# Self-attention scores in 64x64 quarters of the array, projected queries in 64-row tiles

### Which function is being tuned?

```python
def _L0_xattn_ref(x1, x2, Wq, Wkv, Wo, bo):            # HEADS = 16, DIM_HEAD = 64
    q = x1 @ Wq
    k, v = jnp.split(x2 @ Wkv, 2, axis=-1)
    q, k, v = map(_split_heads, (q, k, v))
    attn = jax.nn.softmax(jnp.einsum('bhid,bhjd->bhij', q, k) * SCALE, axis=-1)
    out = jnp.einsum('bhij,bhjd->bhid', attn, v)
    return out.transpose(0, 2, 1, 3).reshape(b, l, h * d) @ Wo + bo

def _L0_attn_ref(x, Wq, Wk, Wv, ln_gamma, ln_beta):    # 16 heads of 16
    dist_w = jnp.abs(idx[None, :] - idx[:, None]) / s
    q = (x @ Wq.T).reshape(b, s, h, d)
    k = (x @ Wk.T).reshape(b, s, h, d)
    v = (x @ Wv.T).reshape(b, s, h, d)
    attn = jnp.einsum('bqhd,bkhd->bhqk', q, k) * scale * dist_w
    attn = jax.nn.softmax(attn, axis=-1)
    out = jnp.einsum('bhqk,bkhd->bqhd', attn, v).reshape(b, s, e)
    return layernorm(out) * ln_gamma + ln_beta

x = x + _L0_xattn_ref(_layernorm(x), ctx_1024, ...)
x = x + _L0_attn_ref(_layernorm(x), ...)
x = x + _L0_ffn_ref(_layernorm(x), ...)
```

### Which lines change?

- `AS`: `kd` becomes a block diagonal of four heads over 64 partitions, twice (partitions 0 to 63 and 64 to 127). The contraction goes over 64 partitions. A matmul is a 64x64 quarter with 256 columns instead of 128 rows x 64 with 512 columns; the four matmuls in a row go to the four quarters and to two banks. Both banks are filled at the second of the two events, 24 matmuls at once (before, 6 at each event).
- `qp`: the queries' halves are kept apart (`qs_hi`, `qs_lo`), two heads over the 128 partitions. A product is three matmuls of 64 rows x 128 (before: two of 128 rows, which gave the low x low product as well), and the two heads of a pair alternate between the upper and lower 64 rows and between two banks. The pair is done at its second event, 12 matmuls at once (before, 4 at each event).
- `q`: ScalarE and VectorE each move 128 partitions in one instruction, before 64 partitions in each of two.
- The key weights take half of their former place, with one load for each quarter instead of two.
- ScalarE and VectorE empty the two banks of a pair one behind the other. All lists of events are in a new order; the set of events is the same but for `("qp", 5, 1)`, which moves from the start of the next iteration (there `("qp", 1, 1)`) to the end of its own.

```diff
 ORDER = [
...
-    ("S", 12), ("PH", 9), ("AS", 0, 0), ("DT", 8), ("LX", 1), ("PL", 9), ("EX", 11), ("EX", 12), ("AS", 0, 1),
...
+    ("PH", 7), ("PL", 7), ("S", 10), ("F3", 3), ("DT", 6), ("DT", 7), ("S", 11), ("S", 12), ("AS", 0, 0), ("X1a",),
+    ("EX", 10), ("nH", "X"), ("nL", "X"), ("PH", 8), ("EX", 11), ("PL", 8), ("PH", 9), ("PL", 9), ("AS", 0, 1),
...
+PAIR_EVENTS = {"qp": 2, "AS": 2}
+
+def banks_filled(e):
+    return (0, 2)[e[-1] % 2] if e[0] in PAIR_EVENTS else 1
...
 def release_event(e):
 
+    if e[0] in PAIR_EVENTS:
+        return e[:-1] + (e[-1] | 1,)
     return {"S": ("EX",) + e[1:], "F4": ("F4b",) + e[1:2]}.get(e[0], e)
...
-        wk_hi, wk_lo = sb("wk_hi", [P, HX, D], F16), sb("wk_lo", [P, HX, D], F16)
+        wk_hi, wk_lo = sb("wk_hi", [P, HX // 2, D], F16), sb("wk_lo", [P, HX // 2, D], F16)
...
-        qs = sb("qs", [P, 2, QH, GT], F16)
+        qs_hi, qs_lo = sb("qs_hi", [P, 2, 2, GT], F16), sb("qs_lo", [P, 2, 2, GT], F16)
...
-        kd = sb("kd", [P, 8, 2, KD, GT], F16)
+        kd = sb("kd", [P, 4, 2, KD, GT], F16)
...
-                for half in range(2):
-                    sp.dma_start(wk_st[w][64 * half:64 * half + 64, :],
-                                 wkT[c:c + 256, :].rearrange("(h e) d -> e h d", e=EX)).then_inc(wk_in[w], 16)
+                sp.dma_start(wk_st[w].rearrange("p (h d) -> p h d", d=D),
+                             wkT[c:c + 256, :].rearrange("(h p) d -> p h d", p=P)).then_inc(wk_in[w], 16)
...
                         for h in range(8):
                             r = slice(E2 * h, E2 * h + E2)
-                            sp.dma_start(kd[r, h], k2[r]).then_inc(kd_in, 16)
+                            sp.dma_start(kd[r, h % 4], k2[r]).then_inc(kd_in, 16)
...
                     elif k == "q":
                         par = e[1] % 2
-                        for pr in range(2):
-                            r = slice(64 * pr, 64 * pr + 64)
-                            last = act.activation(qs[r, par, pr::2, :], two(bank[r, :]), ACT.Copy, scale=EX ** -0.5)
-                        last.then_inc(hi_ready, 1)
+                        act.activation(qs_hi[:, par], two(bank[:]), ACT.Copy, scale=EX ** -0.5).then_inc(hi_ready, 1)
                     elif k == "qp":
-                        act.activation(qp_hi[:, e[1] % 2, :, :, e[2], :], bank[:].rearrange("p (k b q) -> p k b q", k=KD, b=GB),
-                                       ACT.Copy).then_inc(hi_ready, 1)
+                        w, h = e[1:]
+                        if h % 2:
+                            for g in (h - 1, h):
+                                act.activation(qp_hi[:, w % 2, :, :, g, :], ps[it.bank(("qp", w, g))][:].rearrange("p (k b q) -> p k b q", k=KD, b=GB),
+                                               ACT.Copy).then_inc(hi_ready, 1)
...
-                        for pr in range(2):
-                            r, o = slice(64 * pr, 64 * pr + 64), slice(64 - 64 * pr, 128 - 64 * pr)
-                            last = dve.scalar_tensor_tensor(qs[o, par, pr::2, :], two(bank[r, :]), EX ** -0.5, qs[r, par, pr::2, :],
-                                                            ALU.mult, ALU.subtract)
-                        last.then_inc(moved_d, 1)
+                        dve.scalar_tensor_tensor(qs_lo[:, par], two(bank[:]), EX ** -0.5, qs_hi[:, par], ALU.mult, ALU.subtract).then_inc(moved_d, 1)
...
                     elif k == "qp":
                         w, h = e[1:]
+                        if h % 2 == 0:
+
+                            pe.sem_inc(pe_passed, 1)
+                            continue
...
                         for m in range(KD):
-                            for j, wk in enumerate((wk_hi, wk_lo)):
-
-                                last = pe.matmul(bank[:, m * GT:(m + 1) * GT], wk[:, (w % 4) * QH + h, m * P:(m + 1) * P],
-                                                 qs[:, w % 2, h, :], start=(j == 0), stop=(j == 1))
+                            for j, (wk, qa) in enumerate(((wk_hi, qs_hi), (wk_hi, qs_lo), (wk_lo, qs_hi))):
+                                for pr in range(2):
+                                    r, o = slice(64 * pr, 64 * pr + 64), ps[it.bank(("qp", w, h - 1 + pr))]
+                                    last = pe.matmul(o[:, m * GT:(m + 1) * GT], wk[r, (w % 4) * 2 + h // 2, m * P:(m + 1) * P],
+                                                     qa[r, w % 2, h // 2, :], start=(j == 0), stop=(j == 2))
...
                     elif k == "AS":
                         t, m = e[1:]
                         if m == 0:
+
+                            pe.sem_inc(pe_passed, 1)
+                            continue
+                        if t == 0:
+                            pe.sem_inc(pe_passed, 1)
                             whole(("Aq",))
                             pe.wait_ge(kd_in, 128 * i)
-                        for j, (qa, ka) in enumerate(((q2_hi, kd_hi), (q2_hi, kd_lo), (q2_lo, kd_hi))):
-                            for b2 in range(2):
-                                b = 2 * t + b2
-                                last = pe.matmul(bank[64 * b2:64 * b2 + 64, :], qa[:, m, b * S:(b + 1) * S],
-                                                 ka[:, :, m, b * S:(b + 1) * S], start=(j == 0), stop=(j == 2))
+                        pe.sem_inc(pe_passed, 1)
+                        for m in range(2):
+                            for j, (qa, ka) in enumerate(((q2_hi, kd_hi), (q2_hi, kd_lo), (q2_lo, kd_hi))):
+                                for r in range(2):
+                                    half, o = slice(64 * r, 64 * r + 64), ps[it.bank(("AS", t, r))]
+                                    for b2 in range(2):
+                                        b = 2 * t + b2
+                                        last = pe.matmul(o[64 * b2:64 * b2 + 64, m * 256:(m + 1) * 256], qa[half, m, b * S:(b + 1) * S],
+                                                         ka[half, :, m, b * S:(b + 1) * S], start=(j == 0), stop=(j == 2))
```

More of the change, by code:

```diff
@@ L242, in n_full @@
 def n_full(e):
-    return int(e[0] in BANKED)
+    return int(e[0] in BANKED and banks_filled(e) > 0)
 def n_pair(e):
-    return int(e[0] in PAIRED)
+    return banks_filled(e) if e[0] in PAIRED else 0
 def n_moved_d(e):
-    return int(e[0] in BANKED and not freed_by_act(e))
+    return banks_filled(e) if e[0] in BANKED and not freed_by_act(e) else 0
 def n_moved_a(e):
@@ L428, in program @@
         wq_st = stg.rearrange("p (k e) -> p k e", k=KD)
-        wk_st = [o[:, r].rearrange("p a b -> p (a b)").bitcast(F32) for o in (o_hi, o_lo) for r in range(2)]
+        wk_st = [o[:, r].rearrange("p a b -> p (a b)").bitcast(F32)[:, 0:2 * D] for o in (o_hi, o_lo) for r in range(2)]
         ps = [st.enter_context(nc.psum_tensor(f"bank{i}", [P, 512], F32)) for i in range(NBANK)]
@@ L462, in program @@
         nT_in = [sem("nT_in0"), sem("nT_in1")]
-        out_in, dve_passed = sem("out_in"), sem("dve_passed")
+        out_in, dve_passed, pe_passed = sem("out_in"), sem("dve_passed"), sem("pe_passed")
         block = st.enter_context(nc.Block())
@@ L722, in body @@
                         bank = ps[it.bank(e)]
-                    if k in PAIRED:
+                    if k in PAIRED and banks_filled(e):
                         act.wait_ge(full, it.thru(n_full, e))
@@ L730, in body @@
                         w = e[1]
-                        act.wait_ge(wk_in[w], 32)
-                        act.activation(wk_hi[:, QH * w:QH * w + QH, :].rearrange("p a b -> p (a b)"), wk_st[w], ACT.Copy).then_inc(wk_high, 1)
+                        act.wait_ge(wk_in[w], 16)
+                        act.activation(wk_hi[:, 2 * w:2 * w + 2, :].rearrange("p a b -> p (a b)"), wk_st[w], ACT.Copy).then_inc(wk_high, 1)
                     elif k == "C0":
@@ L880, in body @@
                     elif k == "WK":
-                        h = slice(QH * e[1], QH * e[1] + QH)
+                        h = slice(2 * e[1], 2 * e[1] + 2)
                         dve.wait_ge(wk_high, e[1] + 1)
@@ L900, in body @@
                         dve.wait_ge(hi_ready, it.thru(n_pair, e))
-                        for pr in range(2):
-                            r, o = slice(64 * pr, 64 * pr + 64), slice(64 - 64 * pr, 128 - 64 * pr)
-                            last = dve.scalar_tensor_tensor(qs[o, par, pr::2, :], two(bank[r, :]), EX ** -0.5, qs[r, par, pr::2, :],
-                                                            ALU.mult, ALU.subtract)
-                        last.then_inc(moved_d, 1)
-                    elif k == "qp":
-                        d = (slice(None), e[1] % 2, slice(None), slice(None), e[2], slice(None))
-                        low(qp_lo[d], bank[:].rearrange("p (k b q) -> p k b q", k=KD, b=GB), qp_hi[d]).then_inc(moved_d, 1)
+                        dve.scalar_tensor_tensor(qs_lo[:, par], two(bank[:]), EX ** -0.5, qs_hi[:, par], ALU.mult, ALU.subtract).then_inc(moved_d, 1)
+                    elif k == "qp":
```

(22 more changed lines are left out.)

### Where does the old version spend its time?

One profiled execution on the slowest core, in us unless ns is written; L12 is line 12 of the kernel. 1 busy time (PEld: TensorE's weight loads), 2 busy tenths in 40 slices (PEclk: granted clock), 3 DMA queues, 4 the chain that ended last, 5 costly groups with the idle time before them and its releaser, 6 DMA issues.

```text
span 1438.5 us, 43300 instructions
## 1 busy us (share of the span) xinstructions
PE 1328.5 (92%) x14340; PEld 1142.4 (79%) x14340; DVE 1192.1 (83%) x2479; ACT 1153.4 (80%) x2620; POOL 1051.9 (73%) x1274
## 2 busy tenths in 40 slices
PE   2989999999999999999999999999999999998613
PEld 1878788888888888888888888888888888887412
DVE  5767989898888989898888989888998989886634
ACT  4887788888888988888889888888889888876322
POOL 2767887878697887869688787969698787867130
PEclk9999999999999999999999999999999999999865
DMA  7574836555574646556474546556464645556121
GB/s 187 121 171 92 167 79 128 119 109 130 103 152 91 130 104 135 117 110 131 97 148 105 117 111 129 121 110 141 93 134 116 124 109 119 116 90 111 23 51 30
DMA packets 480961, 164.47 MB, mean 114 GB/s; under 512 B 427024, under 2 KB 478352, under 8 KB 480912
## 3 DMA queue, kind: packets, MB, share of 16 engines
q1 hardware_dynamic: 480912, 163.83, 54.7%
HBM read 50.51 MB, written 4.19 MB: 38 GB/s over the span
## 4 chain that ended last, share of the span: by engine, by line
PE 79%; DMA 5%; DVE 5%; ACT 4%; POOL 4%; issue 2%; SPq 2%; POOLq 0%; DVEq 0%; ACTq 0%
PE bank L1083 54%; PE bank L1120 7%; PE bank L1158 5%; PE bank L1220 3%; PE bank L1197 3%; DMA pT<-prob 2%; PE bank L1227 2%; PE bank L1233 2%; PE bank L1208 1%; PE bank L1186 1%; DMA o_lo<-in_wkT 1%; DVE cv L987 1%; ACT E L786 1%; POOL prob L667 1%; SPq L571 1%
## 5 line engine op out<-in xcount | busy, mean ns | idle before, releaser
L667 POOL TENSOR_TENSOR prob<-E,prob 128x512 f16<-128x512 f32 x256 | 310.4, 1218 | 76.2 <-ACT prob L755 75.0
L1083 PE MATMUL bank<-pT,c_hi 128*128 128x256 f16 x2048 | 349.6, 274 | 4.8 <-DMA pT<-prob 3.9
L653 POOL TENSOR_SCALAR E<-E,rden 128x256 f32<-128x256 f32 x512 | 254.8, 514 | 120.8 <-DVE rden L893 120.5
L1083 PE MATMUL bank<-c_hi,qp_hi 128*128 128x256 f16 x1024 | 280.0, 273 | 3.9 <-DVE qp_lo L872 1.8
L1083 PE MATMUL bank<-pT,c_lo 128*128 128x256 f16 x1024 | 280.0, 273 | 0.0
L1083 PE MATMUL bank<-c_lo,qp_hi 128*128 128x256 f16 x1024 | 279.7, 273 | 0.0
L1083 PE MATMUL bank<-c_hi,qp_lo 128*128 128x256 f16 x1024 | 279.7, 273 | 0.0
L786 ACT ACTIVATE E<-bank,nmax 128x256 f32<-128x256 f32 x512 | 236.2, 474 | 18.0 <-DVE nmax L888 15.7
L1083 PEld LDWEIGHTS bank<-pT,c_hi 128*128 128x128 f16 x2048 | 195.7, 98 | 36.3 <-issue 11.2
L872 DVE TENSOR_TENSOR o_lo<-bank,o_hi 128x512 f16<-128x512 f32 x256 | 172.1, 684 | 44.6 <-ACT o_hi L758 43.7
L755 ACT ACTIVATE prob<-E 128x512 f16<-128x512 f32 x256 | 160.9, 634 | 38.0 <-POOL E L653 21.6
(11 more groups left out here) (148 smaller groups left out, 3368.1 us busy)
## 6 DMA issues: line engine op xcount, KB each, us to landing
cst<-in_ctx_n SPq DMA_DIRECT2D x64, 256.0 KB, 3.1
cst<-in_ctx_t SPq DMA_DIRECT2D x64, 256.0 KB, 3.4
xin<-in_x SPq DMA_DIRECT2D x16, 256.0 KB, 2.8
x<-in_x SPq DMA_DIRECT2D x16, 256.0 KB, 2.7
pT<-prob SPq DMA_TRANSPOSE x256, 3.1
kd<-k SPq DMA_DIRECT2D x128, 32.0 KB, 2.0
out_dram<-yo SPq DMA_DIRECT2D x16, 256.0 KB, 4.8
sT<-in_wq SPq DMA_DIRECT2D x4, 256.0 KB, 7.4
```

Source lines behind the costliest of these rows:

```text
L653: last = pool.tensor_scalar(E[:, slot, :, j, :], E[:, slot, :, j, :], rden[:, slot, j:j + 1], 1.0, ALU.mult, ALU.mult)
L667: pool.tensor_tensor(flat(prob[:, e[1] % NP, 1]), flat(E[:, e[1] % NE]), flat(prob[:, e[1] % NP, 0]), ALU.subtract).then_inc(p_low, 1)
L1083: last = pe.matmul(o, a, b, start=(k == 0), stop=(k == n - 1))
```

### What were the times without the change?

| | |
|---|---|
| time, median of 3 | 1439.38 us (1438.94 to 1440.15) |
| the profiled execution | 1440.32 us, span 1438.5 us |
| busy: PE / weight loads / DVE / ACT / POOL | 92% / 79% / 83% / 80% / 73% |
| chain of waits, by engine | PE 79%; DMA, DVE 5% each; ACT, POOL 4% each |
| chain, by line | L1083 54%; L1120 (`qp`) 7%; L1158 (`out`) 5%; L1197 (`AS`) 3% |
| mean granted TensorE clock | 0.971 of full |

### Faster or slower?

The kernel needs nearly the same time, 0.43% more.

The changed kernel takes 1445.04 us (1444.19 to 1448.03), the kernel before 1439.38 us in the same comparison: the ratio is 1.0043, with a 95% interval of 1.0031 to 1.0055. It is slower by 0.4%, where 1411 us was forecast.

What follows compares the result with a forecast made beforehand. The prediction took the matmul engine as the limit from 200 to 1200 us; scores (21 us less) and projected queries (7 us net) gave 1439 - 28 = about 1411 us, between 1397 and 1424 us.

Steps and rivals of the forecast that it cites:

- Matmul time, 28 us less: Matmul engine, 200 to 1200 us: smaller tiled matmuls for scores and projected queries take 28 us off 1439.
- a pair of score events: Scores (`AS`): 24 quarters, four at a time, take 0.77 us in place of 1.42, twice in 16 groups: 21 us less.
- a pair of projected heads: Projected queries (`qp`): 0.65 us in place of 0.87 if 64-row halves run together; 7 us net, up to 15.
- the change of tiling: Matmul engine, between tiled and full-array steps: seems to cost 0.11 us each way; 21 us of the queries' 28 given back.
- the feared case (1510 us): Projected queries: 64-row halves do not run together, 56 us more, scores win nothing, about 1510 us; chance of slower 0.08.
- Issue does not forbid it: Scores on the matmul engine: 48 small tiled matmuls in 0.74 us show issue allows the quarters' 0.77 us.
- All saved time shortens the iteration: From 200 to 1200 us: the matmul engine stays the limit, ScalarE and VectorE losing 38 and 44 us, so 28 us count.
- The new order: Order of events at head and tail of the kernel: taken as neutral, no time given.

### Why was the prediction wrong?

With plain copies in place of the transposing DMAs the changed kernel took 1439.5 us; with the same matmuls in the same order, its waits thinned out to 1998 instructions and the loop's start shifted, it had 31 packets and took 1418.4 us. The fetches cost 21 us. That it was not the thinned waits by themselves shows in a kernel that keeps them and leaves out some matmuls instead (1903 instructions, 29 packets): its iteration is 80.3 us as well.

In the other direction, the old kernel with 57 matmuls of its loop split in two, as long as the changed one but with the same columns streamed, had 140 packets and took 1498.3 us in place of 1436.4. All of these ran with plain copies. With the transposing DMAs in place the stalls make up 10.7 us of the changed kernel's time and the waits for the transposed probabilities 21.3 us, 12.4 of them in the loop. No run took the fetches out of that kernel, so whether it would win back the full 21 us is open.

**Matmul time, 28 us less: right.** The forecast priced a pair of score events at 0.77 us in place of 1.42 and a pair of projected heads at 0.65 us and the change of tiling; measured were 0.78 us and 0.76, or 1.42 for two pairs in a row. The 64-row halves do run together, so that the feared case (1510 us) did not come. The sum of the forecast is 1.3 + 0.4 = 1.7 us an iteration; the matmul engine's busy time fell from 81.5 us an iteration to 79.9 in the changed kernel, and to 79.5 in the one with the program that fits.

**"Issue does not forbid it": the step that failed.** The forecast looked at the rate alone: 48 small matmuls in 0.74 us, faster than any step of the change. It did not count the instructions, and so put the price of a longer program at nothing; the runs put it at about 21 us. The quarters need 48 matmuls an iteration in place of 24 and the heads 96 in place of 64, each with its own weight load: 112 instructions more. The profile of the kernel before showed the sign: 29 packets of instructions for a matmul engine that runs 14340 matmuls and as many weight loads. So few packets mean that the loop was not fetched again.

**All saved time shortens the iteration: too much by a third.** The forecast let the matmul engine stay the limit until the 28 us were gone. With the loop in the store on both sides and the same two of three products of probabilities and values left out, the change took the kernel from 1428.8 to 1413.0 us, 15.7 us less and not 28; the whole change with a program that fits was 18.1 us below its baseline. The iteration fell from 81.5 to 80.3 us, by 1.2 of the 1.7 us. There a second limit stands: the changed kernel with the program that fits and the changed kernel with the products left out have the same iteration of 80.3 us, though the second has 1.0 us less of matmul time in it. In the old order the picture is mixed. With the quarters alone, busy matmul time fell by 0.8 us an iteration and the iteration by 0.3 (81.5 to 81.2; the kernel 1435.6 in place of 1436.4 us, no clear difference); with the products left out instead both fell, by 0.8 and 0.7. Which engine or chain is the second limit was not isolated.

**The new order: taken as neutral.** Alone, in the old kernel, it cost 39 us (1475.3 against 1436.4): in the traces 26 us before the loop was in its stride, 0.5 us an iteration and 9 us behind the loop. The changed kernel does not lose time at the start; with plain copies its loop's first branch comes at 255 us, in the old one at 266. In the changed kernel it is not what holds the time: in this order the kernel with the program that fits reached 1418.4 us. Whether another order would give the rest of the 28 us stays open, as the only run in the old order with pairs brought a bank wait of 4.7 us of its own, and a lower granted clock behind it.

**The waits for transposes in the changed kernel**, 21.3 us for the probabilities, look like a rival cause. They do not explain why the gain stayed away: with plain copies they fell to 7.4 us, the stall put down to issue rose from 10.7 to 25.1 us, and the time kept 3.0 us above its baseline. The idle time stayed at 2.4 us an iteration, so that the one took the place of the other. What these waits would cost once the fetches are gone was not tested. Why the DMA queues' packets took a greater share with transposes (58.6% in place of 54.7) was not tested; with plain copies it did not rise (49.2 against 49.8).

### What carries over to other kernels?

Before a change that cuts matmuls into smaller ones, count the instructions of the loop on the engine that sets the time, weight loads and waits included, and look at the packets of the instruction queue: few for a long loop means that it lives in the store, and that there may be little room. Read the packets again after the change; a stall put down to issue in the middle of a product, once an iteration and always at the same instruction, was the mark of a fetch here. An engine that is busy all the time does not say how close the next limit is: take out work alone, with nothing else changed, and see how much of it comes back.

### What did the runs show of the hardware?

- Loop bodies of 1789, 1903, 1904, 1916, 1917, 1966 and 1998 instructions of the matmul engine stayed in its store (27 to 31 packets in the whole run); bodies of 2031 were fetched anew in each of the twelve repeats, nine packets of about 16 KB each time (140 packets), the whole body and not its surplus.
- The Trainium skill, page "Runtime: NRT & Kernel Launch", section "Instruction fetch mechanics", gives a store of 2048 instructions for this engine, filled in blocks of 256, and says that a taken branch out of the current window of two pages stalls the engine. The runs bear out the stall, and not the window: bodies of up to 1998 instructions were repeated without one packet.
- The section also says that crossing a block is mostly hidden. That holds for eight of the nine packets of an iteration, and not for the one behind the branch, where the engine stood for 0.5 to 3.7 us each time.
- Why 2031 instructions are too many already is open. That such a body touches nine blocks is not enough. The place where the stall begins marks a block's edge: 64 instructions behind the branch in the changed kernel, and 60 in the lengthened old one, whose loop starts four instructions later. Counted from there, the body of 1998 instructions touches nine blocks too (an estimate from the traces' instruction counts).
- The price of the same nine packets differed: about 21 us in the changed kernel, while lengthening the old one cost 62 us. There the packet behind the branch started 1.9 to 3.9 us after it and the stall was 2.5 to 3.7 us; in the changed kernel it started after 1.0 to 1.7 us, 2.1 to 2.6 with plain copies. What makes it start late was not tested. Behind or in the stall the granted clock fell to 0.50 for 3 to 7 us in two of twelve iterations of the lengthened kernel and in three of the changed one with plain copies.
- Four 64x64 quarters run together, and so do two 64-row halves: 24 matmuls of 256 columns in 0.78 us and in 1.42 us. One change of tiling costs about 0.1 us (12 full matmuls take 1.42 us behind a tiled step and 1.31 otherwise). Splitting a 256-column matmul with its weight load into two of 128 columns costs next to nothing (16 in 1.32 us, eight of them halves, against 12 in 1.31).
